# Residual kept token-major: bn_stats norm with per-token scalars, token shift by DMA, token-major down projection

**Trace summary.** One profiled execution on the slowest core, in us unless ns is written; L12 is line 12 of the kernel. 1 busy time (PEld: TensorE's weight loads), 2 busy tenths in 40 slices (PEclk: granted clock), 3 DMA queues, 4 the chain that ended last, 5 costly groups with the idle time before them and its releaser, 6 DMA issues.

```text
span 2054.3 us, 65685 instructions; the slowest of 8 cores (2034.4 to 2054.3 us)
## 1 busy us (share of the span) xinstructions
PE 1935.2 (94%) x27472; PEld 1217.3 (59%) x27472; DVE 1584.9 (77%) x2078; ACT 1508.9 (73%) x2759; POOL 1286.9 (63%) x569
## 2 busy tenths in 40 slices
PE   7789999999999999999999999999999987469989
PEld 4346666666666666666666666666666655213444
DVE  5798888888888888888888888888888853476513
ACT  2357888888888888888888888888888874204643
POOL 1698777777777777777777777777777731200000
PEclk8899999999999999999999999999999996668999
DMA  3033333233433334323343233333233231351110
GB/s 100 8 73 77 94 92 71 66 82 82 109 72 73 84 75 116 76 67 82 72 114 72 71 77 71 94 92 71 66 74 78 70 71 27 78 80 42 46 50 5
DMA packets 67293, 150.03 MB, mean 73 GB/s; under 512 B 16925, under 2 KB 33830, under 8 KB 66606
## 3 DMA queue, kind: packets, MB, share of 16 engines
q1 hardware_dynamic: 66042, 142.68, 28.3%
q10 hardware_dynamic: 960, 3.15, 1.0%
HBM read 44.38 MB, written 2.24 MB: 23 GB/s over the span
## 4 chain that ended last, share of the span: by engine, by line
PE 87%; issue 4%; DVE 4%; POOL 2%; DMA 2%; ACT 1%; SPq 0%; ACTq 0%; POOLq 0%; DVEq 0%
PE D L1497 17%; PE D L1450 9%; PE D L1523 8%; PE D L1461 8%; PE D L1480 7%; PE D L1427 6%; PE D L1509 5%; PE D L1342 5%; PE D L1353 4%; PE D L1385 3%; DVE mxw L1181 2%; PE D L1631 2%; PE D L1612 2%; PE D L1276 1%; PE D L1469 1%
## 5 line engine op out<-in xcount | busy, mean ns | idle before, releaser
L685 POOL TENSOR_TENSOR rn<-ss,mhalf 128x33 f32<-128x33 f32 (+2 forms) x102 | 551.2, 5404 | 163.2 <-DVE ss L1020 150.6
L1497 PE MATMUL D<-WB,XN 128*64 128x512 f32 x1536 | 376.4, 611 | 0.0
L689 POOL TENSOR_TENSOR hh<-hh,rr 128x1024 f32<-128x1024 f32 x96 | 182.6, 1902 | 205.6 <-DVE rr L1070 205.6
L875 ACT ACTIVATE VBUF<-D 128x512 f32<-128x512 f32 x384 | 220.6, 597 | 118.7 <-PE D L1497 114.2
L1065 DVE TENSOR_REDUCE rs<-hh 128x16 f32<-128x1024 f32 x96 | 117.1, 1220 | 210.8 <-ACT hh L837 210.8
L1126 DVE TENSOR_TENSOR TOK<-D,wA 128x1024 f32<-128x1024 f32 x192 | 233.2, 1215 | 0.0
L1480 PEld LDWEIGHTS D<-kTb,qTb 64*32 64x32 f32 x12288 | 134.0, 105 | 157.1 <-issue 150.4
L1018 DVE TENSOR_REDUCE ss<-TOK 128x32 f32<-128x2048 f32 x96 | 218.5, 2276 | 0.0
L1450 PE MATMUL D<-WB,XN 128*128 128x512 f32 x384 | 194.6, 630 | 5.7 <-DVE TOK L1126 4.8
L1523 PE MATMUL D<-VBUF,PTb 128*32 128x128 f32 x6144 | 187.6, 274 | 0.0
L1461 PE MATMUL D<-WB,XN 128*128 128x512 f32 x384 | 181.6, 595 | 0.6 <-DVE TOK L1126 0.6
(11 more groups left out here) (241 smaller groups left out, 4040.0 us busy)
## 6 DMA issues: line engine op xcount, KB each, us to landing
VBUF<-VBUF SPq DMA_DIRECT2D x756, 128.0 KB, 2.4
TAB<-tabs_dram SPq DMA_DIRECT2D x96, 128.0 KB, 2.5
FUSE<-watt_dram SPq DMA_DIRECT2D x24, 256.0 KB, 3.1
WB<-watt_dram SPq DMA_DIRECT2D x12, 512.0 KB, 4.5
WB<-ew_dram SPq DMA_DIRECT2D x1, 2048.0 KB
VBUF<-ew_dram SPq DMA_DIRECT2D x1, 2048.0 KB
w<-W_dram SPq DMA_DIRECT2D x6, 341.0 KB, 4.8
kparts_dram<-hh SPq DMA_DIRECT2D x12, 128.0 KB, 2.6
```

The source lines that it names most:

```text
L685: pool.tensor_tensor(rn[:, st % 2, lo:hi], ss[:, st % 2, lo:hi], mhalf[:, lo:hi], ALU.pow).then_inc(s["powed"], 1)
L689: pool.tensor_tensor(sh, sh, rr[:, :].unsqueeze(2).to_broadcast([P, HEADS, 64]), ALU.mult).then_inc(s["pnorm"], 1)
L875: act.activation(VW[st % 2][:, x, b * CH:(b + 1) * CH], PB[6 + b], ACT.Copy).then_inc(s["v_copied"], 1)
L1497: m = pe.matmul(PB[6 + b][64 * h:64 * h + 64, :], blk_cols(XN, n, 0, 64 * x, 64), WVO[l % 2][:, h, 4 * b:4 * b + 4, :], start=True, stop=True)
```

**Old kernel.**

| | before |
|---|---|
| time, median of 3 runs | 2076.08 us (2071.77 to 2238.0) |
| profiled execution's own time | 2056.21 us |
| span of its slowest core (of 8: 2034.4 to 2054.3) | 2054.3 us |
| TensorE busy (matmul) | 1935.2 us, 94% |
| VectorE busy | 1584.9 us, 77% |
| ScalarE busy | 1508.9 us, 73% |
| GpSimd busy | 1286.9 us, 63% |
| chain that ended last | TensorE 87%, issue 4%, VectorE 4%, GpSimd 2%, DMA 2%, ScalarE 1% |

**Reference program.**

```python
def shift_tokens(t):
    a, s = jnp.split(t, 2, -1)
    s = jnp.pad(s, ((0, 0), (1, 0), (0, 0)))[:, :-1]
    return jnp.concatenate([a, s], -1)
...
def ffn_layer(x, g, bln, W1, b1, W2, b2):
    mu = x.mean(-1, keepdims=True)
    var = ((x - mu) ** 2).mean(-1, keepdims=True)
    xn = (x - mu) / jnp.sqrt(var + 1e-05) * g + bln
    hg = xn @ W1 + b1
    a, gate = jnp.split(hg, 2, -1)
    return a * jax.nn.gelu(gate, approximate=False) @ W2 + b2
...
for i in range(DEPTH):
    x = attn_layer(shift_tokens(x), Wqkv[i], q_scale[i], k_scale[i], Wo[i]) + x
    x = ffn_layer(shift_tokens(x), ln_g[i], ln_b[i], W1[i], b1[i], W2[i], b2[i]) + x
```

**Change tried.** The residual is kept token-major (`XT`); TensorE turns the 16 blocks into it once, ahead of the loop. Attention's output is added to it straight from PSUM by VectorE. SyncE's DMAs build the shifted copy `XSB`, VectorE takes mean and variance by `bn_stats` and `bn_aggr` and applies them as per-token scalars, TensorE turns the result, and ScalarE applies gain and offset on its way out of PSUM. The down projection gives tokens on partitions (its bias is a 342nd row of `W2` against a row of ones), and TensorE turns the new residual for the next layer's projections. On ScalarE the affine and the next layer's input move behind the copies of the values and of the turned probabilities. The shift and spread stages go, so the pipeline's stages are variance, norm, up and down.

```diff
         def ffn_of(st):
             return {stage: st - back for stage, back in
-                    (("shift", 2), ("var", 3), ("pow", 4), ("spread", 4), ("up", 5), ("down", 6)) if 0 <= st - back < G}
+                    (("var", 3), ("norm", 4), ("up", 5), ("down", 6)) if 0 <= st - back < G}
...
+        def late_of(st):
+            return {stage: b for stage, b in ffn_of(st).items() if stage != "var"}
+        def late_copied(engine, st):
+            late = late_of(st)
+            if "up" in late:
+                engine.wait_ge(s["gelu2"], late["up"] + 1)
+            elif "norm" in late:
+                engine.wait_ge(s["affine"], late["norm"] + 1)
...
         # SyncE
+            def shifted_tokens(b):
+                n = b % NB
+                arrived = tokens_in(b)[0]
+                to, of = XSB[b % 3], XT[:, n * P:(n + 1) * P]
+                sp.wait_ge(s["y_added"], b + 1)
+                if b >= 3:
+                    sp.wait_ge(s["norm_f"], b - 2)
+                sp.dma_start(to[:, 0:64], of[:, 0:64]).then_inc(arrived, 16)
+                sp.dma_start(to[1:P, 64:P], of[0:P - 1, 64:P]).then_inc(arrived, 16)
+                above = XT[P - 1:P, (n - 1) * P + 64:n * P] if n else zero_w[0:1, 0:64]
+                sp.dma_start(to[0:1, 64:P], above).then_inc(arrived, 16)
...
+                if n >= 2:
+                    shifted_tokens(n - 2)
                 straddling_windows(n)
...
         # GpSimd
-                        pool.wait_ge(s["late3"], st - 3)
+                        pool.wait_ge(s["norm_f"], st - 5)
                     pool.tensor_tensor(rn[:, st % 2, lo:hi], ss[:, st % 2, lo:hi], mhalf[:, lo:hi], ALU.pow).then_inc(s["powed"], 1)
...
         # ScalarE
+            def next_input(b):
+                n = b % NB
+                act.wait_ge(s["v_ready"], 4 * (b + 1) + 4)
+                act.activation(blk_cols(XN, n)[0:64], D23[0:64, TURN_AT:TURN_AT + P], ACT.Copy)
+                width = P if n + 1 < NB else P - 1
+                act.activation(blk_cols(XN, n, 1, 0, width)[64:128], D23[64:128, TURN_AT:TURN_AT + width], ACT.Copy)\
+                   .then_inc(s["xs_ready"], 1)
...
-                    act.activation(YTK[:, :], D01[:, 0:D], ACT.Copy).then_inc(s["o_tok"], 1)
...
-                    act.activation(XAB, XHB, ACT.Identity, scale=fv[:, 0:1], bias=fv[:, 1:2]).then_inc(s["affine"], 1)
...
-                    shifted(XSB, b).then_inc(s["shift_f"], 1)
...
-                    shifted(blk_cols(XN, b % NB), b).then_inc(s["xs_ready"], 1)
...
+                if "down" in late and not is_last(late["down"]):
+                    next_input(late["down"])
+                if "norm" in late:
+                    act.activation(XAB[b % 2], D23[:, FEAT_AT:FEAT_AT + P], ACT.Identity, scale=fv[:, 0:1], bias=fv[:, 1:2])\
+                       .then_inc(s["affine"], 1)
+                if "up" in late:
+                    gelu(b, 2).then_inc(s["gelu2"], 1)
-                    act.activation(SQB, D23[:, CEN_AT:CEN_AT + P], ACT.Square)
-                    m = act.activation(CEN[b % 3], D23[:, CEN_AT:CEN_AT + P], ACT.Copy)
...
         # VectorE
-                    dve.tensor_tensor(blk_cols(XL, n), blk_cols(XL, n), D23[:, 0:P], ALU.add).then_inc(s["y_added"], 1)
+                    dve.wait_ge(s["pvdone"], g + 1)
+                    x = XT[:, n * P:(n + 1) * P]
+                    dve.tensor_tensor(x, x, D01[:, 0:P], ALU.add).then_inc(s["y_added"], 1)
+                if "var" in ffn:
+                    dve.wait_ge(*tokens_in(b))
+                    dve.bn_stats(bn6[:, :], XSB[b % 3]).then_inc(s["stats_f"], 1)
+                    dve.wait_ge(s["stats_f"], b + 1)
+                    dve.bn_aggr(meanvar[:, b % 3, :], bn6[:, :]).then_inc(s["moments_f"], 1)
+                if "down" in ffn:
+                    dve.wait_ge(s["down"], b + 1)
+                    dve.tensor_tensor(x, x, D23[:, DOWN_AT:DOWN_AT + P], ALU.add).then_inc(s["layer_out"], 1)
...
+                if "norm" in ffn:
+                    b = ffn["norm"]
+                    dve.wait_ge(s["powed"], st + 3)
+                    if b >= 2:
+                        dve.wait_ge(s["late3"], late_number(st - 2))
+                    dve.tensor_scalar(XHB[b % 2], XSB[b % 3], meanvar[:, b % 3, 0:1], rn[:, st % 2, 2 * HEADS:2 * HEADS + 1],
+                                      ALU.subtract, ALU.mult).then_inc(s["norm_f"], 1)
                 if 0 <= st - 1 < G:
                     dve.wait_ge(s["exped"], g + 1)
                     dve.tensor_reduce(rs[:, :], SH[(st - 1) % 2].rearrange("p (a n) -> p a n", n=64), AX.X, ALU.add)\
                        .then_inc(s["summed"], 1)
...
         # VectorE, late_vector
-                    dve.tensor_tensor(XHB, CEN[b % 3], D23[:, SPREAD_AT:SPREAD_AT + P], ALU.mult).then_inc(s["norm_f"], 1)
...
         # TensorE
+            def turn_tokens(c):
+                for b in range(NBLK):
+                    m = pe.transpose(PB[6 + c % 2][:, b * P:(b + 1) * P], blk_cols(XL, c * NBLK + b), ident)
+                m.then_inc(s["xt_turned"], 1)
...
-                pe.transpose(D23[:, 0:P], YTK[:, :], ident).then_inc(s["y_ready"], 1)
...
-                        m = pe.matmul(D23[:, DOWN_AT:DOWN_AT + P], w2[0:fn, f, :], HB3[0:fn, f, :], start=(f == 0), stop=(f == 2))
+                        m = pe.matmul(D23[:, DOWN_AT:DOWN_AT + P], HB3[0:rows, f, :], w2[0:rows, f, :], start=(f == 0), stop=(f == 2))
...
-                    pe.matmul(D23[:, VAR_AT:VAR_AT + 1], SQB, mean_w[:, 0:1], start=True, stop=True).then_inc(s["var_f"], 1)
...
-                    m = pe.transpose(D23[:, SPREAD_AT:SPREAD_AT + P], rn[:, st % 2, 2 * HEADS:2 * HEADS + 1].to_broadcast([P, P]),
-                                     ident)
-                    m = pe.matmul(D23[:, CEN_AT:CEN_AT + P], center_w, XSB, start=True, stop=True)
+                    m = pe.transpose(D23[:, TURN_AT:TURN_AT + P], XT[:, n * P:(n + 1) * P], ident)
+                    m = pe.transpose(D23[:, FEAT_AT:FEAT_AT + P], XHB[late["norm"] % 2], ident)
...
         # TensorE, project_qk, ahead of the queries
-                    pe.wait_ge(s["o_tok"], g - 4)
+                    pe.wait_ge(s["y_added"], g - 4)
```

More of the change, by code:

```diff
@@ L77, in build_program @@
         rr = sb("rr", [P, HEADS])
-        zero_w = sb("zero_w", [P, WIN])
+        zero_w = sb("zero_w", [P, DH])
+        bn6 = sb("bn6", [P, 6])
+        meanvar = sb("meanvar", [P, 3, 2])
         qTb = sb("qTb", [P, PAIRS * P])
@@ L88, in build_program @@
         table_load = sb("table_load", [P, 1])
-        YTK = sb("YTK", [P, D])
         W1S = [sb(f"w1{x}", [P, 2 * FF]) for x in range(2)]
         W2S = [sb(f"w2{x}", [P, 3, D]) for x in range(2)]
-        FVS = [sb(f"fvec{x}", [P, 9]) for x in range(2)]
+        FVS = [sb(f"fvec{x}", [P, 8]) for x in range(2)]
         gl = sb("gl", [P, 2, CH])
@@ L178, in build_program @@
         PR, CM, RK = PRW[:, 0:OB], CMW[:, 0:OB], [r[:, 0:OB] for r in RKW]
-        XAB, SQB = [RKW[0][:, :, :].rearrange("p a e -> p (a e)")[:, x * P:(x + 1) * P] for x in range(2)]
-        CEN = [r[:, :, :].rearrange("p a e -> p (a e)")[:, x * P:(x + 1) * P] for r, x in ((RKW[1], 0), (RKW[1], 1), (PRW, 0))]
+        XAB, XHB = [[r[:, :, :].rearrange("p a e -> p (a e)")[:, x * P:(x + 1) * P] for x in range(2)] for r in RKW]
+        XSB = [hh[:, 4, 384:512], hh[:, 5, 384:512], PRW[:, :, :].rearrange("p a e -> p (a e)")[:, 0:P]]
         QSB = [r.rearrange("p (a d) -> p a d", d=DH) for r in
@@ L248, in build_program @@
             "x1_ready",
+            "xt_turned",
+            "xt_copied",
+            "tok_in0",
+            "tok_in1",
+            "tok_in2",
+            "stats_f",
+            "moments_f",
+            "gelu2",
             "xs0_ready",
@@ L338, in build_program @@
             "rank_eq",
-            "rank_sum1",
-            "rank_sum2",
+            "rank_sums",
             "rank",
@@ L531, in ffn_of, with late_number, is_last, tokens_in @@
             return {stage: st - back for stage, back in
-                    (("shift", 2), ("var", 3), ("pow", 4), ("spread", 4), ("up", 5), ("down", 6)) if 0 <= st - back < G}
-        DOWN_AT, VAR_AT = CH, CH + P
-        SPREAD_AT, CEN_AT = CH + 2 * P, CH + 3 * P
+                    (("var", 3), ("norm", 4), ("up", 5), ("down", 6)) if 0 <= st - back < G}
+        def late_of(st):
+            return {stage: b for stage, b in ffn_of(st).items() if stage != "var"}
+        def late_number(st):
+            return st - 3
+        def is_last(b):
+            return b >= (DEPTH - 1) * NB
+        def late_copied(engine, st):
[4 more added lines that the diff above has]
+                engine.wait_ge(s["affine"], late["norm"] + 1)
+        def tokens_in(b):
+            return s[f"tok_in{b % 3}"], 48 * (b // 3 + 1)
+        DOWN_AT = CH
+        FEAT_AT, TURN_AT = CH + 2 * P, CH + 3 * P
         UP_AT = [[0, 256, 512], [128, 384, 640]]
@@ L608, in _ @@
```

(187 more changed lines are left out.)

48 lines of the change are left out of this document (14 added, 34 removed).

**Predicted.** TensorE bounds the kernel before; a new loop through GpSimd's power was to take most of its 33 us gain. Fusing blocks gain 9 us, others lose 12, transposes add 2: 5 us more, predicted 2080 us, between 2045 and 2115.

**Effect.** The edit cost 1.3% of the run time.

| | before | after |
|---|---|---|
| time, median of 15 runs each | 2074.79 us | 2095.13 us |
| ratio after to before | | 1.0132 (95%: 1.0097 to 1.0166) |
| profiled execution, span of its slowest core | 2054.3 us | 2084.2 us |
| TensorE busy | 1935.2 us | 1913.8 us |
| TensorE's idle time ahead of the query projection, whole span | 5.7 us | 65.2 us |

The kernel became 1.3% slower, about 27 us by the ratio (20 to 34 by its interval). The ratio is of fast runs alone, in which neither half of the chip fell behind; the medians, of all runs, differ by 20 us. TensorE has less to do, and its chain is broken.

What follows compares the result with a forecast made beforehand.

Steps and rivals of the forecast that it cites:

- The prediction's sum: Whole kernel: fusing blocks gain 9 us, the others lose 12 us, transposes ahead of the loop add about 2 us: 5 us more.
- TensorE would gain 0.34 us per block if it stayed the bound: TensorE, 96-block loop: losing the variance matmul (0.12 us) and centering matmul (0.22 us) gains 33 us if TensorE stays the bound.
- The loop through GpSimd's power would take 16.83 us: GpSimd and VectorE: power 5.67 us, VectorE's work 10.86, hand-over and normalization 0.3 make 16.83 us per block, fusing or not.
- new transposes ahead of the blocks: TensorE, ahead of the loop: the transposes there add about 2 us.
- The residual add ends as the query projection starts: VectorE's add ends at 1003.28 us, just as TensorE's query projection starts; it must now end first, so any lateness stalls TensorE.
- tail case: ScalarE's input copies and affine ahead of the GELU make VectorE's add 0.5 us late in every block: 2076 + 48 = 2124 us.
- The GELUs come later: ScalarE copies the next layer's input and does the affine ahead of the GELU; hidden products and add come 0.5 us late.
- ScalarE and VectorE lose work: Both engines also lose work through the change, but neither sets the end in the kernel before; no size given.

**Why the prediction was right in its range and wrong about the cause.**

**The main cause.** The query projection overwrites the PSUM banks that hold attention's output. Before, ScalarE copied that output out right away: the copy ended 0.34 us after the last matmul that weights the values (1000.24 to 1000.58 us):

```profile
1000.30 0.28 ACT L803 ACTIVATE YTK<-D 128x128 f32<-128x128 f32 x1 [0.69 <-PE D L1523]
```

After the change nothing frees the banks until VectorE has added the output to the residual, and VectorE comes to that only behind the products of the feed-forward's hidden layer, which wait for ScalarE's GELUs, and two multiplies of 1.2 us each, 3.6 us after that matmul (1005.63 to 1009.20). TensorE stood idle ahead of its query projections for 65.2 us in all, 5.7 before, and the kernel took 2095.13 us against 2074.79. With the add alone moved ahead of the two multiplies this idle time fell to 4.4 us and the ratio to the kernel before from 1.0132 to 0.9964.

**The number: in the range, and partly by luck.** The prediction's sum had 5 us more, from a loop that turned out not to set the pace; 27 us more came, from another. The range was wide enough for both.

**TensorE would gain 0.34 us per block if it stayed the bound: nearly right, and hidden.** It was read from the variance matmul (0.12 us) and the centering matmul (0.22 us) in the chain of waits. In the changed kernel the new wait is larger than the gain. From 700 to 1200 us TensorE was busy throughout before and for 482.35 of the 500 us after; per block that is 0.61 us of idle time against 0.27 us less work (16.58 us against 16.85), which leaves the 0.34 us by which the block grew. With the add moved and the normalization put behind the softmax row sum, TensorE's chain was whole again: blocks with fusing matmuls took 16.71 us against 17.05 before, the others 16.34 against 16.63, 16.57 against 16.85 in the mean (ratio 0.9859).

**The loop through GpSimd's power would take 16.83 us: right as a size, wrong as the bound.** VectorE's normalization waits for GpSimd's power of the same step, and the row sum behind it starts VectorE's work up to the next power. The prediction added the power's 5.67 us, 10.86 us of that work and 0.3 us for hand-over and normalization. With the add moved early, blocks took 16.82 us, fusing or not, VectorE's one long wait was 1.88 us for the power, and its work from row sum to power took 10.85 us. But in the changed kernel another loop takes 17.19 us: with the normalization alone put behind the row sum, the block stayed at 17.19 us and the ratio at 1.0108. The 2 us that the prediction put on the new transposes ahead of the blocks fit: the first power with a variance column starts at 162.43 us and not at 160.37.

**The residual add ends as the query projection starts: this is the step that failed.** The prediction took the add as just in time and made lateness a tail case of 2124 us. The two rows that it read, the add to 1003.28 us and the projection from 1003.28, stand behind fusing matmuls. Where there are none, in the same trace before, the projection starts at 986.23 us and the add ends at 986.66, 0.43 us too late already:

```profile
986.23 1.98 PE L1450 MATMUL D<-WB,XN 128*128 128x512 f32 x4
...
986.38 0.28 DVE L1042 TENSOR_TENSOR XL<-XL,D 128x128 f32<-128x128 f32 x1
```

From 700 to 1290 us of that trace every add in a fusing step ends within 0.03 us of the projection's start, and every other one 0.32 to 0.43 us behind it. With a hand-over of 0.15 us (1009.20 to 1009.35 after the change) 0.43 makes 0.58 us, and blocks without fusing grew by 0.57 us (16.63 to 17.20); fusing ones, with a hand-over of 0.10 us (1026.41 to 1026.51), grew by 0.11 (17.05 to 17.16). What TensorE saves does not help: the two small matmuls that went are not in this loop, so TensorE only reaches its wait sooner. The add itself hardly moved. From the end of the first half of the turned probabilities to the end of the add the trace before has 7.42 us (1012.91 to 1020.33), the trace after 7.48 us (1001.72 to 1009.20). With the hand-over and TensorE's 9.56 us from the projection to the next turned half the loop is 17.19 us. The path was long before, and harmless, since only the key projection, 1.9 us later, waited for the add.

**The GELUs come later: right, and part of this loop.** The tail case had ScalarE's copies of the next layer's input and the affine delay the GELUs, and so the add, by 0.5 us in every block. They do stand ahead of the GELUs, 0.93 us from the first copy's start to the first GELU (1004.31 to 1005.24), and VectorE waits 0.53 and 0.16 us for the GELUs; but the block grew by 0.34 us, and mostly because TensorE now waits for an add that ends about where it did. With ScalarE's two copies left out VectorE no longer waited for the GELUs and the block took 16.91 us, near the power loop's 16.82.

**ScalarE and VectorE lose work: half right.** ScalarE's busy time fell from 1508.9 to 1406.1 us, VectorE's rose from 1584.9 to 1641.9, since `bn_stats` (0.29 us a block), `bn_aggr` (0.18) and the normalization (0.35) are new on it and less than that went. These three stand behind attention's residual add and are not in the loop that set the pace.

On reading: the Trainium skill, "Perfetto Trace Analysis", section "Optimization Strategy", advises to look at the gaps on the engine one optimizes for and at what releases them. The trace agrees: the busy shares barely moved (94% to 92%), the gap ahead of one group of matmuls grew elevenfold and names its cause: 44.1 of its 65.2 us ended with the residual add.

**What to carry to other kernels.**

A copy that looks like waste may be what frees a buffer early; before it is replaced by its consumer, find who writes that buffer next, and how far back in its engine's queue the consumer stands. List every loop from an engine back to itself over one step and sum each one. Here a change was worth the difference of the longest loops (17.19, 16.82 and 16.57 us per block), and a loop is only harmless until someone waits for its last piece sooner. Read such slack in the shortest kind of step, not in one that happens to have some to spare.

**What the runs showed of the hardware.**

With the add early, blocks with and without the fusing matmuls took the same 16.82 us: the 0.42 us of TensorE's fusing matmuls vanished wholly behind the loop through GpSimd's power. The power's recorded span of 5.67 us for 128x33 elements proved exact enough to sum: VectorE's normalization, which waits for it, started 0.04 us after its recorded end (1005.17 + 5.67 = 1010.84, start at 1010.88).

ScalarE's copy of 128x128 out of PSUM took 0.28 us before the change, the affine of the same size, with scale and bias from SBUF, 0.46 us after it. The Trainium skill, "ScalarE: Activation LUTs", section "What ACT_TABLE_LOAD costs", gives about 93 ns for each such per-partition operand; two of them make 0.19 us by estimate, and the trace agrees with 0.18.
